# Quantised output layer: product taken transposed, its scale and bias applied by ScalarE, GpSimd left with the product of two scales

## The edit

The product is computed the other way round: weights stationary, features on 128 partitions, 448 tokens of a group as columns, so that scale and bias are one value for each partition. ScalarE applies both as it copies the product out of PSUM, TensorE transposes the result back in float32, and VectorE adds x to it out of PSUM into the tile that is stored. GpSimd no longer adds anything here; behind its maximum it multiplies the weight scales by the scale of x, [128, 2]. VectorE makes six of the twelve ratios of the first three groups, ScalarE the other six, and VectorE all four of the last. There are three buffers of integers instead of two. The two small vectors are loaded by feature instead of broadcast over tokens. The moments of the last norm are taken one step behind the statistics, and two of the extremes earlier. The bf16 identity is made after the float32 one, under a semaphore of its own.

```diff
-        x_biased = sb("x_biased", [S, B, D])
+        out_t = [sb(f"out_t{i}", [P, KT, GT]) for i in range(NG)]
         ratio = [sb(f"ratio{i}", [S, GB * D]) for i in range(2)]
-        xi = [sb(f"xi{i}", [S, GB, D], BF16) for i in range(2)]
-        xi_t = [sb(f"xi_t{i}", [P, 2 * GB, S], BF16) for i in range(2)]
+        xi = [sb(f"xi{i}", [S, GB, D], BF16) for i in range(3)]
+        xi_t = [sb(f"xi_t{i}", [P, KT, GT], BF16) for i in range(2)]
...
-        VECTOR_RATIOS = (2, 2, 1, 1)
-        VECTOR_SUMS = [(2, 1), (3, 1)]
...
+            for dest, src in ((ws_col, w_scale), (qb_col, q_bias)):
+                eng.dma_start(dest[:, :], src.rearrange("(k p) -> p k", p=P),
+                              allow_slow_non_contiguous=True).then_inc(late_loaded, 16)
...
-            def add_bias(i):
-                for j in range(2):
-                    b = GB * i + 2 * j
-                    eng.tensor_tensor(x_biased[:, b:b + 2, :], x_all[:, b:b + 2, :], qb_row[:, :, :], ALU.add) \
-                       .then_inc(bias_added, 1)
+            eng.wait_ge(scale_step, 2)
+            eng.partition_all_reduce(abs_all[:, :], abs_row[:, :], P, bass.bass_isa.ReduceOp.max).then_inc(all_max, 1)
             eng.wait_ge(late_loaded, 16 * 3)
-            eng.wait_ge(down_ready, NS)
-            for i in range(NG - 1):
-                eng.wait_ge(x2_added, GB * (i + 1))
-                add_bias(i)
-            eng.wait_ge(scale_step, 2)
-            eng.partition_all_reduce(abs_all[:, :], abs_row[:, :], S, bass.bass_isa.ReduceOp.max).then_inc(all_max, 1)
-            eng.wait_ge(x2_added, B)
-            add_bias(NG - 1)
-            for i in range(NG):
-                for j in range(2):
-                    if (i, j) in VECTOR_SUMS:
-                        continue
-                    eng.wait_ge(scaled_ready, 2 * i + j + 1)
-                    eng.wait_ge(bias_added, 2 * i + j + 1)
-                    half = result[i][:, 2 * D * j:2 * D * j + 2 * D]
-                    eng.tensor_tensor(half, half, x_biased[:, GB * i + 2 * j:GB * i + 2 * j + 2, :]
-                                      .rearrange("s a d -> s (a d)"), ALU.add).then_inc(result_ready[i], 1)
+            eng.wait_ge(scale_step, 4)
+            eng.tensor_scalar(out_scale[:, :], ws_col[:, :], x_scale[:, 0:1], None, ALU.mult) \
+               .then_inc(out_scale_ready, 1)
...
-                    eng.wait_ge(acc_ready, 2 * (i - 1))
-                eng.activation(xi_t[i % 2][:, :, :], bank_b[i % 2][:, 0:2 * GB * S]
-                               .rearrange("p (a s) -> p a s", a=2 * GB), ACT.Copy).then_inc(xi_t_ready, 1)
+                    eng.wait_ge(acc_ready, KT * (i - 1))
+                eng.activation(xi_t[i % 2][:, :, :], bank_b[i % 2][:, 0:KT * GT]
+                               .rearrange("p (k t) -> p k t", k=KT), ACT.Copy).then_inc(xi_t_ready, 1)
+            def answers_out(i):
+                for part in (slice(0, GT),) if i < NG - 1 else (slice(0, 2 * S), slice(2 * S, GT)):
+                    for k in range(KT):
+                        eng.wait_ge(acc_ready, KT * i + k + 1)
+                        eng.activation(out_t[i][:, k, part], bank[2 * (i % 2) + k][:, part], ACT.Identity,
+                                       scale=out_scale[:, k:k + 1], bias=qb_col[:, k:k + 1]).then_inc(out_t_ready, 1)
             eng.wait_ge(scale_step, 7)
-            for i in range(NG):
-                ratios(i)
-                if i >= 1:
-                    xi_out(i - 1)
+            ratios(0)
+            ratios(1)
+            ratios(2)
+            xi_out(0)
+            xi_out(1)
+            eng.wait_ge(out_scale_ready, 1)
+            eng.wait_ge(late_loaded, 16 * 3)
+            answers_out(0)
+            xi_out(2)
+            answers_out(1)
             xi_out(NG - 1)
+            answers_out(NG - 2)
+            answers_out(NG - 1)
...
+            def last_moments(t):
+                eng.wait_ge(norm4.step, max(2 * t, 1))
+                norm_moments(norm4, t)
             def last_stats(t):
                 norm_stats(norm4, t, t)
                 for e in range(2):
                     largest_x(t, e)
-            t0 = B - GB
             for t in range(B + 2):
                 if t < B:
                     largest(t)
+                if t >= B:
+                    eng.wait_ge(x2_added, t - 2)
+                    last_stats(t - 3)
+                    last_moments(t - 4)
                 if t >= 2:
                     update(t - 2)
                 if 1 <= t < B + 1:
                     rcp2(t - 1)
-                if 3 <= t < B + 1:
+                if 3 <= t < B:
                     eng.wait_ge(x2_added, t - 2)
                     last_stats(t - 3)
+                    if t >= 4:
+                        last_moments(t - 4)
                 if t == 1:
                     y_update(NS - 1)
                 if t == 2:
@@ -1504,23 +1505,16 @@
                         norm3_ops(g, 0, 5)
                     if t % GB == 3:
                         norm3_ops(g, 5, NORM_OPS)
-                if t == B:
-                    eng.wait_ge(norm4.step, t0)
-                    for b in range(t0):
-                        norm_moments(norm4, b)
-            for t in range(B - 2, B):
-                eng.wait_ge(x2_added, t + 1)
-                norm_stats(norm4, t, t)
-            eng.wait_ge(norm4.step, t0 + B)
-            for b in range(t0, B):
-                norm_moments(norm4, b)
+            eng.wait_ge(x2_added, B)
+            norm_stats(norm4, B - 1, B - 1)
+            last_moments(B - 2)
+            last_moments(B - 1)
             eng.wait_ge(norm4.step, 2 * B)
             for i in range(NORM_OPS):
                 norm_op(norm4, 2 * B, i, slice(0, B))
-                if i in (2, 4, 6, 8):
-                    largest_x(B - 2 + (i - 2) // 4, i // 2 % 2)
+                if i in (2, 4):
...
             def quantise(i):
-                eng.wait_ge(ratio_ready, i + 1)
+                if VECTOR_RATIOS[i] < GB:
+                    eng.wait_ge(ratio_ready, i + 1)
                 eng.wait_ge(own_ratio_ready, sum(VECTOR_RATIOS[:i + 1]))
                 eng.tensor_scalar(ratio[i % 2][:, :], ratio[i % 2][:, :], QMAX, -QMAX - 1.0, ALU.min, ALU.max) \
                    .then_inc(clipped, 1)
                 eng.wait_ge(clipped, i + 1)
-                if i >= 2:
-                    eng.wait_ge(xi_turned, i - 1)
-                eng.tensor_scalar(xi[i % 2][:, :, :].rearrange("s g d -> s (g d)"), ratio[i % 2][:, :],
+                if i >= 3:
+                    eng.wait_ge(xi_turned, i - 2)
+                eng.tensor_scalar(xi[i % 3][:, :, :].rearrange("s g d -> s (g d)"), ratio[i % 2][:, :],
                                   ROUND_MAGIC, ROUND_MAGIC, ALU.add, ALU.subtract).then_inc(clip_ready, 1)
-            def rescale(i):
-                if i == 0:
-                    eng.wait_ge(ws_loaded, 32)
-                for j in range(2):
-                    eng.wait_ge(acc_ready, 2 * i + j + 1)
-                    eng.scalar_tensor_tensor(out=result[i][:, 2 * D * j:2 * D * j + 2 * D],
-                                             in0=bank[2 * (i % 2) + j][0:S, :], scalar=x_scale[:, 0:1],
-                                             in1=ws_row,
-                                             op0=ALU.mult, op1=ALU.mult).then_inc(scaled_ready, 1)
-                for j in range(2):
-                    if (i, j) in VECTOR_SUMS:
-                        eng.wait_ge(scaled_ready, 2 * i + j + 1)
-                        eng.wait_ge(bias_added, 2 * i + j + 1)
-                        half = result[i][:, 2 * D * j:2 * D * j + 2 * D]
-                        eng.tensor_tensor(half, half, x_biased[:, GB * i + 2 * j:GB * i + 2 * j + 2, :]
-                                          .rearrange("s a d -> s (a d)"), ALU.add).then_inc(vector_result_ready, 1)
+            def add_answers(i):
+                for h in range(2):
+                    b = GB * i + 2 * h
+                    eng.wait_ge(out_turned, 2 * i + h + 1)
+                    eng.tensor_tensor(result[i][:, 2 * D * h:2 * D * h + 2 * D].rearrange("s (b d) -> s b d", b=2),
+                                      x_all[:, b:b + 2, :], bank[4 + h][0:S, :].rearrange("s (b d) -> s b d", b=2),
+                                      ALU.add).then_inc(result_ready, 1)
             eng.wait_ge(scale_step, 6)
             own_ratios(0)
@@ -1593,10 +1581,8 @@
                 quantise(i)
                 if i + 2 < NG:
                     own_ratios(i + 2)
-                if i >= 2:
-                    rescale(i - 2)
-            rescale(NG - 2)
-            rescale(NG - 1)
+            for i in range(NG):
+                add_answers(i)
...
                 for a in range(KT * GB):
-                    j, k = divmod(a, KT)
-                    m = eng.transpose(bank_b[i % 2][:, a * S:(a + 1) * S], xi[i % 2][:, j, k * P:(k + 1) * P],
+                    k, j = divmod(a, GB)
```

(83 more changed lines are left out.)

## The computation

```python
x = x + xattn0(layernorm(x), ctx_1024, ...)      # 16 heads
x = x + ffn0(layernorm(x), ...)                  # shared and one of two experts
x = x + xattn1(layernorm(x), ctx_1024, ctx_1024, mask)
# the last layer, h = layernorm(x):
x_scale = maximum(abs(h).max() / 127.0, 1e-5)    # one number over all 16 x 112 x 256
x_int8 = clip(round(h / x_scale), -128, 127)
acc = x_int8 @ weight_int8.T                     # 256 -> 256
x = x + acc * x_scale * weight_scale.T + bias
```

## Baseline

| what | value |
|---|---|
| time, median of three | 957.97 us |
| profiled execution, its own time | 958.77 us |
| its span on the core | 956.0 us |
| TensorE busy | 903.7 us (95%) |
| VectorE busy | 623.0 us (65%) |
| ScalarE busy | 525.6 us (55%) |
| GpSimd busy | 268.2 us (28%) |
| chain that ended last, shares | PE 88%, DVE 7%, ACT 2%, issue 2%, DMA 1% |
| 925 to 935 us: busy PE, DVE, ACT, GpSimd | 0.00, 9.02, 2.08, 0.38 of 10 us |
| 935 to 945 us: busy PE, DVE, ACT, GpSimd | 6.20, 8.61, 5.58, 6.33 of 10 us |
| 945 to 956 us: busy PE, DVE, ACT, GpSimd | 4.34, 7.28, 0.92, 4.97 of 11 us |
| granted clock of TensorE | 1.00 to 926 us, 0.86 from 926 to 927, 0.50 from 927 on |
| the last product of the attention ends, the scale's maximum is reduced | 924.6 us, 931.7 us |
| last sum on VectorE ends | 953.0 us |

### Its profile

The page is one execution under the profiler, slowest core; times in us unless marked ns, Lnnn a source line. Parts: engine busy times, 40 slices in busy tenths (PEclk is TensorE's granted clock), DMA queues, the critical chain, the costliest instruction groups (busy, mean ns, idle before and its releaser), DMA issues.

```text
span 956.0 us, 19821 instructions
## 1 busy us (share of the span) xinstructions
PE 903.7 (95%) x6730; PEld 794.5 (83%) x6730; DVE 623.0 (65%) x1634; ACT 525.6 (55%) x1258; POOL 268.2 (28%) x337
## 2 busy tenths in 40 slices
PE   5889999999999999999999999998989999998864
PEld 4779888898888988889898898887878999996643
DVE  6766666767667676676766767665654666348777
ACT  4655565555655556555565555654742555446633
POOL 1323333333333333333433334333100000041214
PEclk9999999999999999999999999999999999999985
DMA  9230000000000000000000000000550142265502
GB/s 290 97 106 17 2 18 5 21 16 5 16 5 21 16 5 16 5 21 16 5 16 5 21 14 7 0 5 9 162 190 20 54 169 85 63 193 163 155 6 77
DMA packets 29459, 50.56 MB, mean 53 GB/s; under 512 B 2480, under 2 KB 24080, under 8 KB 27648
## 3 DMA queue, kind: packets, MB, share of 16 engines
q1 hardware_dynamic: 27888, 46.42, 15.6%
q0 software_dynamic: 1536, 3.67, 1.3%
HBM read 41.83 MB, written 8.26 MB: 52 GB/s over the span
## 4 chain that ended last, share of the span: by engine, by line
PE 88%; DVE 7%; ACT 2%; issue 2%; DMA 1%; POOL 0%; DVEq 0%
PE bank L1648 27%; PE bank L1677 10%; PE bank L1841 9%; PE bank L1696 9%; PE bank L1861 8%; PE bank L1662 8%; PE bank L1630 6%; PE bank L1717 5%; PE bank L1950 2%; PE bank L1968 1%; DVE norm_stats L1023 1%; PE bank L1811 1%; PE bank L1609 1%; PE bank L1957 1%; DMA x_all<-in_x 1%
## 5 line engine op out<-in xcount | busy, mean ns | idle before, releaser
L664 POOL TENSOR_TENSOR probs<-probs,row_rcp 112x375 f32<-112x375 f32 x256 | 202.4, 813 | 415.8 <-DVE row_rcp L1118 415.3
L784 ACT ACTIVATE probs<-bank,neg_max 112x375 f32<-112x375 f32 x256 | 144.4, 570 | 69.0 <-DVE neg_max L1112 68.9
L1677 PE MATMUL bank<-ident,probs 112*125 112x112 f32 x768 | 129.1, 277 | 2.3 <-DVE probs_t L1123 2.3
L1677 PEld LDWEIGHTS bank<-ident,probs 112*125 112x125 f32 x768 | 113.8, 187 | 18.2 <-issue 3.3
L1112 DVE TENSOR_REDUCE neg_max<-bank 112x1 f32<-112x375 f32 x256 | 123.3, 539 | 7.6 <-PE bank L1662 7.5
L1123 DVE COPY probs_t<-bank 125x336 f32<-125x336 f32 x128 | 64.7, 506 | 70.1 <-PE bank L1677 66.8
L756 ACT ACTIVATE k_parts<-bank 128x376 fp32r<-128x376 f32 x128 | 62.1, 485 | 69.3 <-PE bank L1648 69.3
L1648 PE MATMUL bank<-ctx_hi,wk_hi 128*128 128x376 f32 x256 | 97.2, 380 | 2.3 <-DVE k_parts L1103 1.5
L759 ACT ACTIVATE v<-bank 125x512 f32<-125x512 f32 x96 | 57.4, 598 | 57.2 <-PE bank L1648 57.1
L1696 PE MATMUL bank<-probs_t,v 125*64 125x112 f32 x1536 | 87.7, 263 | 0.6 <-ACT probs_t L772 0.6
L1696 PEld LDWEIGHTS bank<-probs_t,v 125*64 125x64 f32 x1536 | 74.0, 137 | 16.9 <-issue 16.7
(11 more groups left out here) (208 smaller groups left out, 1877.0 us busy)
## 6 DMA issues: line engine op xcount, KB each, us to landing
stage<-in_ffn_up SPq DMA_DIRECT2D x6, 1024.0 KB, 5.4
stage<-in_ffn_down SPq DMA_DIRECT2D x6, 1024.0 KB, 7.5
ctx_raw<-in_ctx_t SPq DMA_DIRECT2D x16, 375.0 KB, 3.4
ring_late<-in_ctx_t SPq DMA_DIRECT2D x10, 375.0 KB, 6.8
ring_late<-in_ctx_n SPq DMA_DIRECT2D x10, 375.0 KB
routed<-xn SPq DMA_DIRECT2D x1, 2240.0 KB, 11.1
rows_in<-routed SPq DMA_DIRECT2D x5, 448.0 KB, 6.1
answers<-y_rows SPq DMA_DIRECT2D x10, 224.0 KB, 2.7
```

Of the source, the lines that this page charges most:

```text
L664: eng.tensor_tensor(probs[s][:, :], probs[s][:, :], row_rcp[:, s:s + 1].broadcast_to([S, C]), ALU.mult).then_inc(probs_ready, 1)
L784: eng.activation(probs[r][:, :], SCORE_BANKS[i][0:S, 0:C], ACT.Exp, bias=neg_max[:, r:r + 1], accum_out=row_sum[:, r:r + 1]).then_inc(exp_ ...
L1677: t = eng.transpose(turn_bank(i, project)[0:CJ, j * S:(j + 1) * S], probs[QUAD * v + i][:, j * CJ:(j + 1) * CJ], ident[0:S, 0:S])
```

## On the chip

New time over old: 0.9966, so close to no change.

The changed kernel took 953.29 us (median of 7 runs, 951.54 to 954.93) against 956.46 us of the kernel before in the same seven rounds (954.56 to 958.02): a ratio of 0.9966, with a 95% interval of 0.9951 to 0.9982. It is faster by 3.2 us.

What follows compares the result with a forecast made beforehand. Behind the scale it took the kernel before to be bound by VectorE, with GpSimd beside it. Terms of -1.5 (scale), -3.0 (tail) and +0.7 (stores) made 958.0 - 3.8, so 954.2 us, between 951.8 and 957.6.

Steps and rivals of the forecast that it cites:

- The scale comes 1.5 us sooner: Ahead of the common scale: moving twelve moments earlier gives 1.0 us, taking two extremes from the reciprocal root 0.5.
- GpSimd slows VectorE: Behind the scale: a rounding took 1.64 us while GpSimd added the bias, 0.69 with GpSimd still; the change removes GpSimd's sums.
- So the clock decides: Behind the scale: last sum as late as before at half clock, some 4.5 us sooner at full; rate doubles mid-tail.
- full-clock term: Behind the scale: at TensorE's full clock the last sum would come some 4.5 us sooner.
- 957.5 us that the forecast gave for the low clock: Whole kernel: about 957.5 us if only the clock stays low, without a late scale product.
- Kept at work: TensorE in the tail: kept at work as at the kernel's start, so its rate is expected to double mid-tail.
- Stores closer together: Kernel's end: the eight stores come closer together and give back some 0.7 us.
- The case against, a late scale product: Behind GpSimd's maximum: scale product 4 us later still and clock low, ScalarE holds the integers back, kernel takes 960.5 us.
- The sum of terms: Whole kernel: 958.0 - 3.8, from -1.5 ahead of the scale, -3.0 in the tail and +0.7 for the stores.

## Afterwards

### Why the prediction was right

**The main cause.** The last stage was bound by VectorE and is now carried by TensorE, with ScalarE taking the scale and bias, and TensorE's clock doubled in the middle of it. From the factors of the ratios to the last sum (the tail) it took 20.54 us before, VectorE busy for 18.39 of them; it takes 16.66 us now, VectorE busy for 13.73. With TensorE kept busy by products that nothing uses, so that the clock stayed up, the old form took 18.72 us, the old form with GpSimd silent as well 18.52, and the new one 15.88: at equal clock the new form is 2.6 us shorter than the old one with GpSimd silent. Another 1.46 us come from work moved out of the way ahead of the scale (7.94 to 6.48 us from the last update but one to the reduction), and 1.14 us are given back behind the last sum. The measured gain is 3.2 us, a ratio of 0.9966 (0.9951 to 0.9982). The forecast of 954.2 us missed the 953.29 us by 0.9 us. The kernel before itself came out at 956.46 us over seven runs and not at 958.0, so the gain was 3.2 us where 3.8 were forecast.

**The scale comes 1.5 us sooner: right.** The forecast put 1.0 on twelve moments moved out and 0.5 on two extremes taken from the reciprocal root. With just these put back into the changed kernel, the distance was 7.94 us again against 6.48. Of the 1.46 us only 0.9 reached the last sum in that trace, as the clock rose at 941.0 us in both executions and the later work met it sooner. The split between moments and extremes was not measured.

**GpSimd slows VectorE: right in kind, smaller in what it is worth.** Rounding 1024 elements took 1.64 us beside GpSimd's additions and 0.69 us without. The old kernel with GpSimd silent behind its maximum had a tail of 18.89 us, 1.65 us shorter, though VectorE had six more sums to do; but the clock rose in that tail too, and with the clock kept up in both, silence brought 0.2 us. By the Trainium skill, "SBUF — State Buffer", section "SBUF: two separate sides", GpSimd and VectorE share a pair of ports that one of them holds for a whole instruction when VectorE works in a two-port mode or has two inputs in SBUF. The trace agrees: clip and rounding, SBUF to SBUF, went from 0.69 to 1.6 us, while the rescaling out of PSUM took 0.70 us with GpSimd at work or silent.

**"So the clock decides": not refuted, and mis-sized.** By the forecast the last sum would come as late as in the old kernel if TensorE stayed at 1.2 GHz, and 4.5 us sooner at 2.4 GHz; it expected the rate to double in the middle of the tail. The granted clock went from 0.50 to 1.00 at 941.0 us, 9.3 us into a tail of 16.66, and so no group of turned answers took the 1.75 us of the sum; they took 1.04. The full-clock term was too small (among its parts, a sum on VectorE took 0.65 us and not 0.75). With the clock kept up the last sum came 6.1 us sooner, 1.46 ahead of the scale and 4.66 in the tail. The forecast then used that term whole and left out that the tail would run slow until the clock rose, which cost 0.8 us (16.66 against 15.88). The two misses have opposite signs and leave 0.9 us, so the closeness of the number is in part luck.

What the changed kernel takes when the clock stays low to its end was not run, and no profiled execution shows it. An estimate from the chain of waits: behind the rise at 941.0 us TensorE stands in it for another 5.2 us, which at half the rate would take 5.2 us more. The tail would be about 21.9 us, longer than the old 20.54 by nearly what the earlier scale gained. Two runs bear the half rate out: 1.8 us of low clock taken away saved 0.8 us, and a gap that made the low clock last 1.7 us longer cost 0.9 us beside the 1.3 us of the gap itself. By this estimate nearly the whole gain hangs on the rise. (The 957.5 us that the forecast gave for the low clock do not follow from its terms: a last sum as late as before gives 958.0.)

Why the clock rises is less clear than the forecast had it. "Kept at work" held: TensorE was busy nearly without a stop from 939.2 us. But with the moments put back that stretch began at 940.4 us, and the clock rose at 941.0 all the same; and the kernel before had TensorE busy without a stop from 945.5 to 949.9 us and stayed at 0.50. What sets the moment these runs do not show. By the Trainium skill, "TensorE: Matmul & The Clock Gate", Part 1, the array runs at 1.2 GHz by default and at 2.4 GHz while kept busy, and the moment of the change differs from run to run; the trace agrees with the two rates (0.50 and 1.00 granted, products 1.70 and 0.92 us).

**Stores closer together: right in sign.** 0.7 us were allowed; from the last sum to the end it is 4.13 us against 2.99, 1.1 more. Three more traces of the new form have 3.4 to 3.5 us here, three more of the old form 2.9 to 3.4, so some 0.6 us are typical. That the stores' spacing causes it was not tested.

**The case against, a late scale product: it didn't happen.** GpSimd was silent for 7.16 us behind its maximum and then made the product, so ScalarE waited 0.29 us for it, off the chain. The margin is narrow. The first group's answers were ready at 940.00 us, and TensorE turned them from 941.23 on, so 1.2 us at most. But behind them ScalarE itself waited only 0.20 and 0.35 us before the stretch at the end where TensorE waits for it, so a delay of more than about half a microsecond may well have moved the end (an estimate, not tested).

**The sum of terms.** Forecast -1.5, -3.0 and +0.7. Traces: -1.46, -3.88 and +1.14, together -4.20; the rest of the kernel was 0.69 us slower in this one execution. The term that was mis-sized is the tail, by 0.9 us.

### What to carry to other kernels

Where two engines share a stage and one of them is GpSimd, price what its work costs VectorE's SBUF-to-SBUF operations (here 0.69 to 1.64 us), not only what it takes over. A product taken with output features on partitions turns a scale and a bias by column into one operation of ScalarE, and pays 32 transposes on TensorE; that is worth it when VectorE binds, and the chain of waits tells. TensorE must then run at its full clock: price such a form at both rates. Order work ahead of a global reduction by what stands in front of the last item, and on GpSimd keep sums away from the front of that reduction. Look at the first microseconds too when an edit near the end makes a kernel slower.

### What the runs showed that was not expected

GpSimd stood for 5.9 to 7.4 us between an elementwise operation and a reduction over partitions, in either order. Behind the reduction it was 6.91 us before, 7.16 changed, 7.01 and 7.37 in two experiments, 7.36 and 7.38 in two more; from an addition to the reduction 5.87 us (one trace), and there it delayed the scale. In the kernel before the second of these was hidden: its additions ended well ahead of the maximum, which waited 12.43 us for VectorE.

At the kernel's start GpSimd stood for 10.5 and 10.2 us in the two kernels in which VectorE makes all eight sums, and for 0.5 us in the kernel before and the changed one. TensorE's first instruction came at 12.31 and 11.98 us for it instead of 9.60. No run shows why.

The scatter of whole runs has little to do with the tail. Ten runs of the changed kernel with TensorE kept at work there had spans of 948.5 us at a mean clock of 0.998 to 955.0 us at 0.991, so the clock was low elsewhere. One such place is 850 us ahead of the change: between 70 and 80 us the clock is 0.83 in the profiled execution before, 1.00 in the changed one, and 0.66 to 1.00 in those of the experiments. Others are 40 to 50 us (1.00 before, 0.83 changed) and 660 to 700 us (0.96 in three experiments, 1.00 in the rest). The stretch from 70 to 80 us, first of the old kernel with TensorE kept at work (span 957.4 us), then of the changed kernel:

```profile
70.00:80.00 10.00, 8.80 (x42) 8.80 (x43) 5.87 (x14) 4.62 (x13) 3.16 (x4) 0.66 0.00 0
```

```profile
70.00:80.00 10.00, 8.16 (x69) 7.51 (x71) 8.41 (x19) 5.09 (x15) 3.16 (x4) 1.00 0.00 0
```

Counts of products say nothing of the rate here, as different work falls into the stretch: the kernel before started 77 at a clock of 0.83. What each low stretch costs was not measured. A difference of 1.5 us at the end of such a kernel is best read inside the traces.

At the start of the kernel the records give the clock as 1.00 while sixteen products took 3.73 us, and 1.95 us at 92 us: the granted clock of a kernel's first microseconds is not to be trusted without the durations beside it.
